# Third comparison set of the last layer's units, split between VectorE and ScalarE

**Trace summary.** The page is one execution under the profiler, slowest core; times in us unless marked ns, Lnnn a source line. Parts: engine busy times, 40 slices in busy tenths (PEclk is TensorE's granted clock), DMA queues, the critical chain, the costliest instruction groups (busy, mean ns, idle before and its releaser), DMA issues.

```text
span 141.1 us, 3652 instructions; the slowest of 8 cores (140.3 to 141.1 us)
## 1 busy us (share of the span) xinstructions
PE 125.8 (89%) x1544; PEld 71.1 (50%) x1544; DVE 86.0 (61%) x209; ACT 71.6 (51%) x145; POOL 31.1 (22%) x48
## 2 busy tenths in 40 slices
PE   5996698998888889999998969999898979999980
PEld 3643476666334344445445947433377656444540
DVE  6289933084920066685975371693896963699962
ACT  4547860065364669784874444452211841875500
POOL 8728700000000000000000890100193004660000
PEclk9999999999999999999999999999999999999999
DMA  4899950000000000000000000000000000254001
GB/s 120 191 245 323 294 209 5 0 5 2 2 0 5 0 0 0 0 0 0 5 0 0 5 0 5 0 0 5 0 0 0 2 5 5 64 150 132 5 0 57
DMA packets 4367, 6.48 MB, mean 46 GB/s; under 512 B 944, under 2 KB 3104, under 8 KB 4352
## 3 DMA queue, kind: packets, MB, share of 16 engines
q1 hardware_dynamic: 3888, 5.64, 14.2%
q0 software_dynamic: 288, 0.60, 1.5%
q10 hardware_dynamic: 176, 0.02, 0.1%
HBM read 4.85 MB, written 0.20 MB: 36 GB/s over the span
## 4 chain that ended last, share of the span: by engine, by line
PE 74%; DVE 13%; ACT 6%; issue 3%; DMA 2%; DVEq 0%; ACTq 0%
PE psum L708 24%; PE psum L931 7%; PE psum L526 4%; PE psum L889 3%; PE psum L834 3%; PE psum L538 2%; PE psum L787 2%; PE psum L920 2%; PE psum L646 2%; PE psum L1027 2%; PE psum L939 2%; PE psum L532 2%; PE psum L976 2%; PE psum L813 2%; DMA qk_weights<-qk 2%
## 5 line engine op out<-in xcount | busy, mean ns | idle before, releaser
L708 PE MATMUL psum<-keys_and_wv_then_pairs,w_w 128*64 128x392 f32 (+4 forms) x144 | 25.5, 506 | 1.3 <-DVE keys_and_wv_then_pairs L1216 1.1
L475 POOL TENSOR_SCALAR map_c<-keys_and_wv_then_pairs,vectors 32x392 f32<-32x392 f32 (+1 forms) x8 | 6.9, 864 | 61.2 <-DVE keys_and_wv_then_pairs L1253 60.6
L708 PEld LDWEIGHTS psum<-keys_and_wv_then_pairs,w_w 128*64 128x64 f32 x144 | 11.6, 135 | 14.4 <-issue 11.4
L538 PE MATMUL psum<-idle_zeros 128*128 128x256 bf16 x86 | 13.8, 297 | 1.1 <-DVE table_warmer L1081 1.1
L931 PE MATMUL psum<-reached,act_tables 128*32 128x392 f16 (+2 forms) x288 | 12.4, 306 | 0.8 <-ACT argument L1646 0.8
L708 PE MATMUL psum<-keys_and_wv_then_pairs,w_dw 128*64 128x336 f32 (+2 forms) x48 | 8.6, 506 | 2.2 <-DVE keys_and_wv_then_pairs L1187 1.1
L538 PEld LDWEIGHTS psum<-idle_zeros 128*128 128x128 bf16 x86 | 7.9, 105 | 5.2 <-issue 2.8
L1239 DVE TENSOR_SCALAR keys_and_wv_then_pairs<-psum,vectors 64x392 f32<-64x392 f32 (+5 forms) x15 | 8.2, 547 | 2.3 <-PE psum L708 2.2
L931 PEld LDWEIGHTS psum<-reached,act_tables 128*32 128x32 f16 x288 | 6.3, 96 | 5.8 <-DVE reached L1385 1.6
L1572 ACT ACTIVATE keys_and_wv_then_pairs<-psum,vectors 64x392 f32<-64x392 f32 (+5 forms) x15 | 7.8, 517 | 2.9 <-PE psum L708 2.7
L1586 ACT ACTIVATE keys_and_wv_then_pairs<-psum 64x392 f32<-64x392 f32 (+5 forms) x15 | 6.5, 434 | 4.5 <-PE psum L708 4.2
(11 more groups left out here) (208 smaller groups left out, 236.7 us busy)
## 6 DMA issues: line engine op xcount, KB each, us to landing
w_l<-pack_l SPq DMA_DIRECT2D x1, 704.0 KB, 10.5
weighted<-argument SPq DMA_DIRECT2D x6, 98.0 KB, 2.7
weighted<-argument POOLq DMA_DIRECT2D x6, 98.0 KB, 3.0
w_dw<-pack_dw SPq DMA_DIRECT2D x2, 256.0 KB, 8.3
w_gate<-pack_gate SPq DMA_DIRECT2D x1, 464.0 KB, 7.6
x_windows<-xw SPq DMA_DIRECT2D x2, 196.0 KB, 3.0
x_parity<-xp SPq DMA_DIRECT2D x1, 392.0 KB, 5.3
near_products<-xq SPq DMA_DIRECT2D x1, 392.0 KB, 6.6
```

What stands on the lines that cost most here:

```text
L475: nc.gpsimd.tensor_scalar(inner(PC, r0, nr)[at:at + 32], src[:, first:first + nr, 1 + q:1 + q + SIDE - 1:2], V[lanes, VCOL["vb"]:VCOL["vb" ...
L538: nc.tensor.matmul(psum[:, bk, 0:IDLE], zeros[:, 0:128], zeros[:, :], start=True, stop=True)
L708: mm = nc.tensor.matmul(psum[MAIN[h], bk, 0:n * SIDE], w[:, x, h, :], maps[h][:, span(h, first, n, entries), x:x + SIDE], start=(x == 0 an ...
```

**Timings so far.**

| | before |
|---|---|
| time, median of 3 runs | 142.96 us (142.76 to 143.12) |
| profiled execution: its own time / span of its slowest core | 143.03 us / 141.1 us |
| spans of the 8 cores | 140.3 to 141.1 us |
| TensorE matmuls busy | 125.8 us (89% of the span) |
| VectorE busy | 86.0 us (61%) |
| ScalarE busy | 71.6 us (51%) |
| chain that ended last, by engine | PE 74%, DVE 13%, ACT 6%, issue 3%, DMA 2% |

**Reference program.**

```python
_BK = jnp.array([-2.0, -1.5, ..., 1.5, 2.0], dtype=jnp.float16)      # 17 breaks; _A, _B, _C have 16 values each
def wsilu(x):
    xh = x.astype(jnp.float16)
    idx = jnp.clip(jnp.searchsorted(_BK, xh, side='left') - 1, 0, _A.shape[0] - 1)
    quad = _A[idx] * xh * xh + _B[idx] * xh + _C[idx]
    y = jnp.where(xh < _BK[0], jnp.float16(0.0), jnp.where(xh >= _BK[-1], xh, quad))
    return y.astype(out_dtype)
...
h = conv1x1(x, dc0_w, dc0_b); h = wsilu(h); h = depthwise3x3(h, dc2_w, dc2_b)
out = conv1x1(h, dc3_w, dc3_b) + x
f = wsilu(conv1x1(out, ffn0_w, ffn0_b))          # 32 -> 128 channels
f1, f2 = jnp.split(f, 2, axis=1)
out = (conv1x1(f1 + f2, ffn2_w, ffn2_b) + out + x) * quant_step
```

**Patch.** For units 2 to 5, VectorE makes comparison set 2 for argument copies 0 and 1 alone, and ScalarE makes it for copies 2 and 3 with a second `Sign` instruction, right behind its set 3. For this set VectorE's comparison becomes a two-operation instruction (`is_ge`, then minus 0.5) in all six units, so that its values are -0.5 or 0.5; the table for copies 2 and 3 holds half the step. TensorE waits for a new semaphore, `slice_set`, ahead of set 2 of these units.

```diff
+SHARED_SET, DVE_ARGS = 2, 2
...
             def table(u, coef, bk, s):
                 n = unit_width(u)
                 for j in range(4):
-                    mm = nc.tensor.matmul(psum[32 * j:32 * j + 32, bk, 0:n], tab[:, coef, s, :],
+                    half = s == SHARED_SET and u >= FIRST_F and j >= DVE_ARGS
+                    mm = nc.tensor.matmul(psum[32 * j:32 * j + 32, bk, 0:n], tab[:, coef, THR_SETS if half else s, :],
...
                         pe.wait_ge(S["sign_set"], u + 1)
+                    if s == SHARED_SET and u >= FIRST_F:
+                        pe.wait_ge(S["slice_set"], u - FIRST_F + 1)
                     mm = table(u, 0, A_BANK, s)
...
                 for s in sets:
-                    nc.vector.tensor_scalar(masks[:, u % 2, s, :, 0:n], argument_copies(u), vcol(f"t{s}"), None,
-                                            ALU.is_ge).then_inc(S["mask_set"], 1)
+                    if s == SHARED_SET:
+                        args = slice(0, DVE_ARGS if u >= FIRST_F else 4)
+                        nc.vector.tensor_scalar(masks[:, u % 2, s, args, 0:n], argument_copies(u)[:, args, :],
+                                                vcol(f"t{s}"), 0.5, ALU.is_ge, ALU.subtract).then_inc(S["mask_set"], 1)
+                    else:
+                        nc.vector.tensor_scalar(masks[:, u % 2, s, :, 0:n], argument_copies(u), vcol(f"t{s}"), None,
+                                                ALU.is_ge).then_inc(S["mask_set"], 1)
...
                 nc.scalar.activation(masks[:, u % 2, DVE_SETS, :, 0:n], argument_copies(u), ACT.Sign,
                                      bias=vcol(f"t{DVE_SETS}")).then_inc(S["sign_set"], 1)
+                if u >= FIRST_F:
+                    args = slice(DVE_ARGS, 4)
+                    nc.scalar.activation(masks[:, u % 2, SHARED_SET, args, 0:n], argument_copies(u)[:, args, :], ACT.Sign,
+                                         bias=vcol("t2s")).then_inc(S["slice_set"], 1)
```

More of the change, by code:

```diff
@@ L143 @@
        "qb", "kb", "vb", "d0b", "d2b", "d3b", "f2b", "quant", "f0b0", "f0b1", "f0b2", "f0b3", "d0b4", "f0b4", "c0",
-       "t0", "t1", "t2", "t3"]
+       "t0", "t1", "t2", "t3", "t2s"]
 VCOL = {n: i for i, n in enumerate(VEC)}
@@ L225, in program @@
         V2 = sb("scaled_vectors", [128, 12])
-        tab_sb = sb("act_tables", [128, 3 * THR_SETS * 32], F16)
+        tab_sb = sb("act_tables", [128, 3 * (THR_SETS + 1) * 32], F16)
         ones_sb = sb("tap_ones", [128, (TAPS + 1) * 128], F16)
@@ L406, in program @@
             bc_mm inv_mask wv_ready pair_ready v_mm mixed
-            h_mm xh_ready rep_in0 rep_in1 rep_in2 rep_soft0 rep_soft1 rep_soft2 rep_mm rep_act rep_dve mask_set sign_set a_mm t1_ready b_mm t3_ready c_mm f_ready
+            h_mm xh_ready rep_in0 rep_in1 rep_in2 rep_soft0 rep_soft1 rep_soft2 rep_mm rep_act rep_dve mask_set sign_set slice_set a_mm t1_ready b_mm t3_ready c_mm f_ready
             d2_mm x4_ready x5_ready c_clear seeded xh_dve f2_mm out_sums y_done out_done""".split()
@@ L902, in _ @@
                 values_of(n)
-            tab = tab_sb[:, :].rearrange("p (a i m) -> p a i m", a=3, i=THR_SETS)
+            tab = tab_sb[:, :].rearrange("p (a i m) -> p a i m", a=3, i=THR_SETS + 1)
             def clear(bk):
@@ L1367, in _ @@
             steps = table_steps()
-            first_a, first_b = (float(np.float16(t[0])) + float(steps[n, 4 * DVE_SETS:].sum()) / 2
+            first_a, first_b = (float(np.float16(t[0])) + float(steps[n, 4 * SHARED_SET:].sum()) / 2
                                 for n, t in enumerate((QUAD, LIN)))
@@ L1819, in core_weights @@
     below = np.nextafter(thr.astype(np.float16), np.float16(-np.inf)).astype(np.float32)
-    thr[4 * DVE_SETS:] = -(thr + below)[4 * DVE_SETS:] / 2
+    between = -(thr + below) / 2
+    thr[4 * DVE_SETS:] = between[4 * DVE_SETS:]
     vecs = [L0[n] for n in ("go", "bo", "gp", "bp", "g1", "b1", "g2", "b2", "g3", "b3", "g4", "b4")]
@@ L1825, in core_weights @@
     steps = table_steps()
-    first_c = float(np.float16(CONST[0])) + float(steps[2, 4 * DVE_SETS:].sum()) / 2
+    first_c = float(np.float16(CONST[0])) + float(steps[2, 4 * SHARED_SET:].sum()) / 2
     out["vec"] = np.stack([np.tile(c, 4) for c in vecs]
                           + [np.repeat(L3["dc0_b"], 4), np.repeat(L3["ffn0_b"][0:32], 4), np.full(128, first_c, np.float32)]
-                          + [np.tile(thr[4 * n:4 * n + 4], CH) for n in range(THR_SETS)], 1)
+                          + [np.tile(thr[4 * n:4 * n + 4], CH) for n in range(THR_SETS)]
+                          + [np.tile(between[4 * SHARED_SET:4 * SHARED_SET + 4], CH)], 1)
     return out
@@ L1836, in constants @@
     steps[:, 4 * DVE_SETS:] /= 2
-    tab = np.zeros((CH, 4, 3, THR_SETS, CH), np.float16)
+    tab = np.zeros((CH, 4, 3, THR_SETS + 1, CH), np.float16)
     for n in range(NTHR):
@@ L1840, in constants @@
             tab[range(CH), n % 4, c, n // 4, range(CH)] = steps[c, n]
+            if n // 4 == SHARED_SET:
+                tab[range(CH), n % 4, c, THR_SETS, range(CH)] = steps[c, n] / 2
     ones = np.zeros((128, TAPS + 1, 4, CH), np.float16)
```

**After the run.** The edit cost 0.62% of the run time.

The kernel after takes 143.9 us, the median of 7 runs (143.56 to 144.37), against 143.09 us (142.76 to 143.31) before: a ratio of 1.0062, 95% interval 1.0045 to 1.0079 (ratios are estimates of their own, not quotients of the two medians). It is slower by about 0.8 us.

What follows compares the result with a forecast made beforehand. From 120 us three engines work in a ring, and what releases nearly gapless TensorE in units 4 and 5 decides the end. Bank B about 1.15 us late, perhaps 0.1 absorbed: 142.96 + 1.05, about 144.0 us (143.4 to 144.6).

Steps and rivals of the forecast that it cites:

- That the time goes up by about 1 us: Whole kernel: 142.96 + 1.05, about 144.0 us; chance 0.85 for slower.
- That the extra Sign delays the move of the arguments of units 4 and 5, and with it unit 4's copies: Unit 2, ScalarE: the extra Sign stands before the argument move, so unit 4 begins about 0.87 us later, near 129.45 us.
- That unit 2 itself needs no term: Unit 2: the prediction followed its extra Sign to unit 4's copies and gave no delay for TensorE's work in unit 2.
- That unit 4's second Sign and the constant seed behind it: Unit 4: set 2 complete near 131.9 us, seed ends near 132.4 us, bank B closes about 1.15 us late.
- That VectorE's saving is off the path, as VectorE can run ahead: Each changed unit: VectorE gets back about 0.2 us but can run ahead, while ScalarE's added 0.87 us lies on the path.
- The strongest way to the other side: Unit 4: another transfer sets its copies' arrival, ScalarE catches up, VectorE's 0.2 us shows, 142.5 us; faster chance 0.06.

**Why the kernel got slower, and where the prediction was right and where not.**

The main cause: the second Sign of unit 2 (the half of comparison set 2 that ScalarE took over, in the first of the four units) costs ScalarE 0.85 us at a place where two things wait right behind it: ScalarE's own move of the arguments of units 4 and 5, which their copies by DMA need, and TensorE's matmuls of unit 2's set 2. With the set shared in the three later units alone the kernel takes 142.98 us, 0.9994 of the time before (0.9973 to 1.0015); with it shared in unit 2 alone it takes 143.99 us, 1.0074 of it (1.0056 to 1.0091), which covers the 1.0062 of the whole change. The two-operation comparison and the larger tables are in the first of these kernels as well, so they are not the cause.

**That the time goes up by about 1 us: right, a little too much.** The prediction gave 144.0 us from 142.96; measured were 143.9 against 143.09 us, so +0.8 us where +1.05 was summed up; the interval of the ratio, 0.64 to 1.13 us, holds both.

**That the extra Sign delays the move of the arguments of units 4 and 5, and with it unit 4's copies: right, but not by the same amount on all cores.** The move starts about 0.85 us later on every core (4.17 us behind the first argument move, not 3.32), as predicted (0.87). The Trainium skill, "Perfetto Trace Analysis", section on the Tensor Engine instruction's timeline, says that ScalarE, VectorE and GpSimd take their instructions strictly in order. The trace agrees: on the slowest core the move begins at 124.56 us, as the Sign ends, though TensorE had finished its inputs by 123.14 us. The Trainium skill, "DMA: Bandwidth & Descriptors", section on the anatomy of one DMA, says that a wait for a semaphore is made by the issuing sequencer and not by the transfer engines. The trace agrees: GpSimd's issue began at 125.42 us, after 2.41 us of waiting for the move. With the move 0.85 us late, unit 4's Sign began about 1.0 us later on cores 0, 2, 4 and 6 of the profiled execution (median 9.07 against 8.05 us) and only 0.25 us later on cores 1, 3, 5 and 7 (median 8.38 against 8.13 us). The metric is the slowest core, and in this execution the cores with late copies set it. A Sign of the same size that nobody reads, put into the kernel before at this place, delays the copies alone and costs 0.50% (ratio 1.003 to 1.007).

**That unit 2 itself needs no term: wrong; this step was left out.** The prediction followed the second Sign to the copies and began to count at unit 4. But TensorE needs unit 2's set 2 in the middle of 48 matmuls that ran without a gap before; it now waits 0.41 to 0.42 us there, unit 2's first multiplication on VectorE, which needs these matmuls, starts 0.6 us later (4.88 against 4.28 us after the first argument move), and behind it TensorE has next to no gaps with which to win that back. On cores 1, 3, 5 and 7, whose copies came only about 0.25 us later, the chain that ends last runs from there through TensorE: on core 1 the last results are computed 0.47 us later (17.69 against 17.22 us). With unit 2's set 2 made late on VectorE, and the copies untouched, the kernel takes 143.62 us, 1.0049 of the time before (1.0029 to 1.007).

The two ways overlap, since unit 4 begins when the later of copies and TensorE's earlier work is there: 0.50% by late copies alone, 0.49% by a late set 2 alone (which was made 0.14 us later than in the change), 0.74% by both. These ratios, each good to about 0.2%, do not prove it by themselves. The traces show it: with late copies alone TensorE waits 1.18 us for unit 4's comparisons on the slowest core, and with both, in the kernel that shares the set in unit 2 alone, 0.53 us at the same place, where these copies were there only 0.1 us earlier: the rest is TensorE's own earlier work, which ends later there. So a sum by the copies alone came out near the measured time by luck: in the traced execution the copies are the later of the two on the slowest cores, and hide the step that was left out.

**That unit 4's second Sign and the constant seed behind it (ScalarE's fill of the constant bank) add some 0.3 us: right in size within unit 4, wrong in the part that holds TensorE.** Unit 4's Sign began at 129.35 us on the slowest core, 1.60 and 0.94 us of Sign followed, and set 2 was complete at 131.80 us (131.9 predicted). TensorE waited 0.15 us for it. The seed ended at 132.18 us, and only the loading of the constants' weights waited for it, 0.17 us, while the matmuls ran on. On every core unit 4's first multiplication on VectorE came 3.05 to 3.06 us behind that unit's full Sign, 2.75 to 2.81 us before: the 0.3 us, made by the wait for set 2 and not by the seed. The closing of unit 4's bank B (its linear coefficients), the point at which the prediction took its sum, started at 133.03 us (133.1 predicted), which is 0.95 us later than before, counted from the first argument move of each slowest core, where 1.15 was predicted. In the time the term does not show: with the set shared in unit 2 alone unit 4 has no second Sign, the distance is 2.76 to 2.80 us again, and the kernel takes 143.99 us, no less than with the whole change.

**That VectorE's saving is off the path, as VectorE can run ahead: right for the time, not for the reason.** A half set takes 0.42 us, a full one 0.62 us; VectorE's busy time fell from 86.0 to 85.5 us. In unit 4 VectorE could not run ahead: before, on the slowest core, it worked with next to no idle time from the comparisons of the late copies (128.63 us) to the first multiplication (131.33 us), and after the change it waits 0.34 us for TensorE ahead of that multiplication, which in turn waited for ScalarE's half. What may be a trace of the saving shows between the first multiplications of units 4 and 5: 3.14 us on all cores after the change, 3.18 or 3.19 us on seven of eight before. With the set shared in units 3 to 5 alone saving and second Signs together are worth nothing that can be measured (0.9994); no run takes the saving alone.

**The strongest way to the other side, that the copies land as early as before and the time falls to 142.5 us: not what happens.** The copies landed later, though on cores 1, 3, 5 and 7 by a median of only 0.25 us of the 0.85. With unit 2 left as it was and the arguments moved as early as before, the set shared in the other three units gives 142.98 us beside 142.99 us, so no gain is left once ScalarE does its half. And with copies on time unit 2's late matmuls cost by themselves (0.49%).

Left open: the stretch from the start of the last results (`y_out`) to the end of the span was 3.0 us after and 3.4 us before on the median core. It took back part of the 0.83 us by which these results came later. It was also short (3.0 to 3.2 us) in every kernel of the experiments, also in the one as fast as before, so it is not put down to the change; no run isolates it.

**What to carry to other kernels.**

Before work is moved to an engine that is less busy, read its instruction list at the place, not its share of the span: ScalarE was busy for 51% of it, but right behind the new instruction stood a move on which two later units depended, and right beside it a gapless engine that needed the result. Follow an added instruction to everything that waits for its engine next, and for its result, in the first unit of a pipeline too. An engine that runs without a gap sets the price: here time won on another bought nothing that the time shows, and with copies on time a wait of 0.63 us put into it once, in unit 2, was still 0.56 us at the last results of the median core.

**What the runs showed of the hardware.**

The same delay of a transfer's issue did not delay all cores' data alike. In the profiled executions of the three kernels in which the arguments of units 4 and 5 moved 0.85 us later, unit 4's copies were there 8.86 to 9.54 us after the first argument on cores 0, 2, 4 and 6, and 8.35 to 8.69 us on cores 1, 3, 5 and 7; in the kernel before the two groups lie together (7.87 to 8.30 us and 7.93 to 8.21 us). In the kernel after, the second of the two transfers that SyncE issues for unit 4 took 3.49 to 3.83 us from issue to landing on the first group and 2.80 to 3.16 us on the second; before it was 2.51 to 3.02 us and 2.65 to 2.72 us. A late core also occurs without the delay: with the set shared in units 3 to 5 alone the copies of core 4 were there at 8.61 us. One execution of each kernel was traced, and in other runs after, cores of the second group were long as well (141.9 us on core 5 in one, 142.0 us on core 7 in another). What decides it was not isolated.
